# Single fp32 products in place of three fp32r products, for two small matrix products of a sequence layer

**Trace summary.** The page is one execution under the profiler, slowest core; times in us unless marked ns, Lnnn a source line. Parts: engine busy times, 40 slices in busy tenths (PEclk is TensorE's granted clock), DMA queues, the critical chain, the costliest instruction groups (busy, mean ns, idle before and its releaser), DMA issues.

```text
span 284.3 us, 4478 instructions
## 1 busy us (share of the span) xinstructions
PE 246.4 (87%) x1525; PEld 182.6 (64%) x1526; DVE 180.0 (63%) x482; ACT 116.4 (41%) x267; POOL 89.9 (32%) x80
## 2 busy tenths in 40 slices
PE   8289989986979767959889999999999999999850
PEld 3268856865577645424666777787777777777650
DVE  3699998798789986895933544444334444444284
ACT  3347678664325545514203333222333333323343
POOL 1589500592343340010057533333223330000013
PEclk9759999996999995968999999999999999999995
DMA  7950000019400022001024866566665664200004
GB/s 210 367 166 0 2 1 1 0 9 387 197 0 0 3 74 74 0 0 40 0 53 127 267 198 185 181 196 190 176 172 176 188 189 148 76 0 2 1 4 144
DMA packets 14641, 29.88 MB, mean 105 GB/s; under 512 B 2976, under 2 KB 8992, under 8 KB 14624
## 3 DMA queue, kind: packets, MB, share of 16 engines
q1 hardware_dynamic: 13088, 24.42, 26.1%
q0 software_dynamic: 1536, 5.24, 6.9%
HBM read 27.30 MB, written 2.36 MB: 104 GB/s over the span
## 4 chain that ended last, share of the span: by engine, by line
PE 58%; DVE 29%; ACT 5%; issue 4%; DMA 2%; SPq 1%; POOL 0%; DVEq 0%; ACTq 0%
PE bank L1262 22%; PE bank L1234 7%; PE bank L1252 7%; DVE cv_sb L754 4%; PE bank L1125 4%; PE bank L1114 3%; DVE st L674 3%; PE bank L1244 3%; PE bank L1223 3%; DVE sp_sb L774 2%; DVE nmr L690 1%; PE bank L1073 1%; DMA w_full<-in_w_in 1%; PE bank L1061 1%; DVE cv_sb L815 1%
## 5 line engine op out<-in xcount | busy, mean ns | idle before, releaser
L1262 PEld LDWEIGHTS bank<-y_parts,hot 128*128 128x128 f32 x480 | 58.9, 188 | 11.5 <-issue 11.2
L1262 PE MATMUL bank<-y_parts,hot 128*128 128x256 f32 x480 | 65.1, 288 | 0.0
L429 POOL DMA_INDIRECT sz_sb<-xf_rows,tok_u x32 | 36.4, 1138 | 69.0 <-DVE gate L991 48.5
L996 DVE TENSOR_SCALAR hot<-c_sb 128x1024 fp32r<-128x1024 f32 x32 | 24.2, 755 | 30.8 <-PE bank L1262 30.8
L642 ACT ACTIVATE sz_sb<-bank 128x128 f32<-128x128 f32 x32 | 8.9, 278 | 71.3 <-PE bank L1234 71.3
L981 DVE SCALAR_TENSOR_TENSOR y_parts<-bank,gate_s,y_parts 128x256 fp32r<-128x256 f32 x32 | 15.5, 484 | 29.0 <-ACT y_parts L630 29.0
L1061 PE MATMUL bank<-xT_high,w_high 128*128 128x512 f32 x56 | 23.7, 422 | 1.6 <-DVE xT_low L739 1.6
L1063 PE MATMUL bank<-xT_high,w_low 128*128 128x512 f32 x56 | 23.1, 413 | 0.0
L1062 PE MATMUL bank<-xT_low,w_high 128*128 128x512 f32 x56 | 23.0, 410 | 0.0
L754 DVE SCALAR_TENSOR_TENSOR cv_sb<-xi_sb,ch_sb,cv_sb 128x512 f32<-128x512 f32 x21 | 22.1, 1051 | 0.7
L1234 PE MATMUL bank<-ring,sz_sb 128*64 128x128 f32 x256 | 21.0, 285 | 0.0
(11 more groups left out here) (161 smaller groups left out, 452.4 us busy)
## 6 DMA issues: line engine op xcount, KB each, us to landing
ring<-in_w_exp SPq DMA_DIRECT2D x32, 512.0 KB, 3.7
w_full<-in_w_in SPq DMA_DIRECT2D x7, 256.0 KB, 5.4
x_sb<-in_x SPq DMA_DIRECT2D x4, 256.0 KB, 3.9
xf_rows<-xn_sb SPq DMA_DIRECT2D x2, 512.0 KB, 2.9
out_x<-x_sb SPq DMA_DIRECT2D x4, 256.0 KB, 2.2
wh_sb<-in_w_h2i SPq DMA_DIRECT2D x1, 512.0 KB, 6.8
wo_sb<-in_w_out SPq DMA_DIRECT2D x1, 512.0 KB, 7.6
su_sb<-in_w_su SPq DMA_DIRECT2D x1, 512.0 KB, 7.3
```

The lines of the kernel that those rows point to most:

```text
L429: pool.indirect_dma_start(out=xg[:, j % RING, :], out_offset=None, in_=xf_dram, in_offset=bass.IndirectOffsetOnAxis(ap=tok_u[:, j:j + 1], ...
L996: v.tensor_scalar(hot[:, q % HOTS, :], token_no, tokf[:, bass.ds(it * RING + q, 1)], None, ALU.is_equal).then_inc(hot_ready, 1)
L1262: ins = t.matmul(total[i], hot[:, q % HOTS, P * i:P * (i + 1)], y_parts[:, q % 2, part, :], start=False, stop=False)
```

**Old kernel.**

- time, median of 3 runs: 284.77 us
- span of the profiled execution, core 0: 284.3 us
- mean granted TensorE clock: 0.934
- busy: PE / DVE / ACT / POOL: 246.4 / 180.0 / 116.4 / 89.9 us
- chain that ended last, by engine: PE 58%, DVE 29%, ACT 5%, issue 4%, DMA 2%
- PE busy of 65 to 75 us, granted clock there: 8.49 us, 0.66
- PE busy of 75 to 84.7 us, granted clock there: 7.91 us, 1.00
- DVE busy of 84.7 to 98 us: 12.87 us of 13.3

**Computes.**

```python
def attn(x, w_norm, W_in, w_conv, dt_bias, A_log, W_h2i, W_out):
    xn = rmsnorm(x) * w_norm
    z, xi, dt, Bm, Cm = split(xn @ W_in.T)
    xi = silu(causal_conv(xi, w_conv))           # 4 taps, per channel
    dt = softplus(dt + dt_bias)
    dA = exp(dt * -exp(A_log))
    u = (dt * mean_of_head(xi))[..., None] * Bm
    # scan over the tokens: h = dA_t * h + u_t ; y_t = sum(h * C_t, axis=-1)
    y = einsum('blh,ih->bli', y, W_h2i)          # the spread
    y = y * silu(z)
    return einsum('bli,di->bld', y, W_out) + x   # the mix

x = x + layernorm(attn(layernorm(x), ...))
x = x + layernorm(shared_expert_and_64_routed_experts(layernorm(x), ...))
```

**Modification.** Spread and mix are one fp32 matmul per pair of operands, on the unsplit buffers. Gone are the high and low buffers of both weights, of the scan's product `c` and of the gated channels `cv`, the instructions that fill them on GpSimd, ScalarE and VectorE, and their semaphores. What waited for the splits waits for the operands themselves.

```diff
@@ GpSimd
-            for n, (full, high, low, loaded) in enumerate(((wh_sb, wh_high, wh_low, wh_loaded),
-                                                           (wo_sb, wo_high, wo_low, wo_loaded))):
-                pool.wait_ge(loaded, 16)
-                g.tensor_copy(high[:], full[:]).then_inc(mixw_high_ready, 1)
-                pool.wait_ge(mixw_high_ready, n + 1)
-                g.tensor_tensor(out=low[:], in0=full[:], in1=high[:].bitcast(F32), op=ALU.subtract)\
-                    .then_inc(mixw_ready, 1)
...
-            mixed_low(0, 0, CI)
-            mixed_low(1, 0, 2)
@@ ScalarE
-                if h:
-                    c_high_part(0, 0)
-                    c_high_part(0, 1)
...
-            cv_high_part(0, 0, 2)
-            c_high_part(1, 0)
-            cv_high_part(0, 2, CI)
-            c_high_part(1, 1)
...
-            cv_high_part(1, 0, 1)
             root(var, group(0))
             root(var, group(1))
-            cv_high_part(1, 1, 2)
             normalise(xl_sb, rows(xn_sb), 0, 3, ln_ready)
-            cv_high_part(1, 2, CI)
@@ VectorE
             convolve(1, 1)
-            c_low_part(0, 0)
-            c_low_part(0, 1)
             convolve(1, 2)
...
                 gate(1, 3, CI)
-                mixed_low(2)
-                mixed_low(3)
                 x1_stats(0)
...
             gate(0, 2, CI)
-            c_low_part(1, 0)
             scan(1, 1)
-            c_low_part(1, 1)
@@ TensorE, spread
-                pe.wait_ge(c_low_ready, R * (h + 1))
+                pe.wait_ge(hc_ready, R * (h + 1))
...
-                        t.matmul(bank[b][:], wh_high[:, r, cc], xT_high[:, r, tt], start=(r == 0), stop=False)
-                        t.matmul(bank[b][:], wh_high[:, r, cc], xT_low[:, r, tt], start=False, stop=False)
-                        ins = t.matmul(bank[b][:], wh_low[:, r, cc], xT_high[:, r, tt],
-                                       start=False, stop=(r == R - 1))
+                        ins = t.matmul(bank[b][:], wh_sb[:, r, cc], c_sb[:, r, tt], start=(r == 0), stop=(r == R - 1))
@@ TensorE, mix
-                    if h and c >= 2:
-                        pe.wait_ge(cv_low_late, c - 1)
-                    else:
-                        pe.wait_ge(cv_low_ready, CI * h + c + 1)
+                    pe.wait_ge(gated_ready, CI * h + c + 1)
...
-                        t.matmul(o, cv_high[:, c, tt], wo_high[:, c, :], start=(c == 0), stop=False)
-                        t.matmul(o, cv_high[:, c, tt], wo_low[:, c, :], start=False, stop=False)
-                        ins = t.matmul(o, cv_low[:, c, tt], wo_high[:, c, :], start=False, stop=(c == CI - 1))
+                        ins = t.matmul(o, cv_sb[:, c, tt], wo_sb[:, c, :], start=(c == 0), stop=(c == CI - 1))
...
-            pe.wait_ge(mixw_ready, 1)
+            pe.wait_ge(wh_loaded, 16)
             spread(0, 0, 2)
...
-            pe.wait_ge(mixw_ready, 2)
+            pe.wait_ge(wo_loaded, 16)
             mix(0)
```

More of the change, by code:

```diff
@@ L105, in program @@
             pass
-        with nc.sbuf_tensor("cv_low", [P, CI, T], F32R) as cv_low:
-            pass
         hot = sb("hot", [P, HOTS, T], F32R)
@@ L116, in program @@
         xT_low = sb("xT_low", [P, KD, T], F32R)
-        with nc.sbuf_tensor("cv_high", [P, CI, TAPS - 1 + T], F32R) as cv_high:
-            pass
         xi_sb = sb("xi_sb", [P, CI, TAPS - 1 + T])
@@ L127, in program @@
         w_high = sb("w_high", [P, KD, NPROJ * P], F32R)
[L129 to L136, removed]
+        wh_sb = sb("wh_sb", [P, R, DI])
+        wo_sb = sb("wo_sb", [P, CI, D])
         gw_sb = sb("gw_sb", [P, KD, E])
@@ L243, in program @@
         pool_link = sem("pool_link")
[L244 to L250, removed]
         xs_ready = sem("xs_ready")
@@ L528, in leave @@
                 a.activation(dst, bank[4 + n % 4][:], func).then_inc(ready, 1)
[L530 to L541, removed]
             for h in range(2):
@@ L776, in scan @@
                 v.tensor_tensor(c_sb[:, r, s], sp_sb[:, r, s], c_sb[:, r, s], ALU.mult).then_inc(hc_ready, 1)
[L778 to L783, removed]
             def finish_dt(h):
@@ L830, in x1_stats @@
                 stats(rows(x_sb), g)
[L832 to L837, removed]
             def leave_transposed(h, first):
```

**Estimate beforehand.** A relay between VectorE and TensorE sets the end up to the last mix; behind it the order is fixed. The last mix comes 7 us earlier, less half a microsecond for slips: 278.2 us, between 275.3 and 281.8 us.

**Outcome.** Faster: a run takes 2.9% less time than it did.

The changed kernel takes 276.13 us, the median of 4 runs (275.40 to 277.54); the kernel before beside it took 284.49 us. The ratio is 0.9705, 95% interval 0.9655 to 0.9755: 8.4 us less, against 6.6 us forecast.

The account below looks back on a forecast made before the run.

Parts of the forecast that it names:

- The path from VectorE to TensorE: Up to the last mix at about 98 us, a relay between VectorE and TensorE was claimed to set the end.
- The schedule in the prediction: Projections end at 61 us, second-half scans 74, mix 0 from 71 to 77.3, spread 1 to 84.4, mix 1 to 91.5.
- The price of fp32 on TensorE: Each spread 7.1 us and each mix 7.2 us, against about 5.7 us with three products; some 6 us more in all.
- the prediction's 7 us: VectorE takes the last mix at about 90.5 to 91.5 us instead of 97.97, counted as a gain of 7 us.
- the half microsecond taken off for slips: An allowance of half a microsecond subtracted from the 7 us gained at the last mix.
- The danger named: Gaps before mix 0 lower TensorE's clock; 21 us of fp32 products run at half speed, costing some 20 us; slower: 0.04.

**Why the prediction was right, and where its sizes were off.**

The two products are the spread (16 heads to 512 channels) and the mix (512 channels to 256 features); each is made for the first half of the tokens (spread 0, mix 0) and for the second (spread 1, mix 1), and VectorE takes up the last results of mix 1 behind its layer-norm work: the last mixes. `c` is the scan's product, which the spread reads. Before, each was the sum of three products of high and low parts, stored in fp32r, the rounded form of fp32; splitting an operand into its parts is the split.

**The main cause is not the product but GpSimd's splitting of the two weights, which slowed VectorE.** With these splits alone taken out of the kernel before, the time fell from 284.43 to 277.69 us, 6.1 us by the measured ratio of 0.9785; with them alone put back into the changed kernel, as passes whose result nothing reads, it rose from 276.13 to 281.69 us. While they run, three convolution steps of VectorE take 7.0 us; without them, 2.33 us. The prediction had said this. No other engine waits for these passes: they end at 32.56 us, and the first product that needs a split weight starts at 66.51 us.

The Trainium skill, page "SBUF — State Buffer", section "Who interferes with whom", says that a VectorE instruction with two SBUF inputs contends with a GpSimd instruction that reads SBUF. The trace agrees: the step with two tensors takes 2.35 us each (7.04 / 3) beside GpSimd and some 0.78 us (2.33 / 3) alone.

**The other splits and the slower products nearly cancel.** With the weight splits gone and three fp32r products kept, dropping the splits of `c` and of the gated channels as well took the kernel from 277.69 to 272.23 us, 5.3 to 5.5 us. The fp32 products of the changed kernel (276.13 us) then cost 3.1 us by the ratios, 3.9 us by the medians. So the change is a gain of about 12 us by splits that are gone, half of it and a little more the weights', less 3 to 4 us by slower products.

**The path from VectorE to TensorE was right, with one entry that came out by luck.** The schedule in the prediction put the end of the projections at 61 us, of the second half's scans at 74, of mix 0 at 77.3, of spread 1 at 84.4 and of mix 1 at 91.5. The trace has 60.5, 74.0, 77.0, 83.9 and 90.8. But it let mix 0 run from 71 to 77.3 us, 6.3 us for work that it had itself priced at 7.2 us. Mix 0 took 7.26 us, and ended on schedule only because it began at 69.72 us, 1.3 us early.

**The price of fp32 on TensorE was a little high.** The prediction took 7.1 us for a spread and 7.2 us for a mix, from other fp32 products of the kernel; they cost 6.87 and 6.90 us. With three fp32r products on the unsplit operands instead, spread 1 and mix 1 cost 5.50 and 5.66 us. The prediction counted some 6 us more on TensorE for all four; at the end of the kernel the price is 3 to 4 us. That fits the traces, in which mix 0, spread 1 and mix 1 together take 21.0 us in fp32 and 17.4 us in fp32r, while spread 0 costs little: in fp32 its first piece ends at about the time of VectorE's last convolution (64.0 and 63.9 us), and VectorE waits 0.64 us for its second.

The Trainium skill, page "FP8 and Floating Point Precision", section "TensorE Precision Notes", says that true fp32 makes four passes through the array. If an fp32r product is one pass, the trace agrees nearly: a 512-column fp32 product costs 6.87 / 8 = 0.86 us and an fp32r one 5.50 / 24 = 0.23 us, 3.7 times as much.

**Forecast (6.6 us) and measurement (8.4 us) lie 1.8 us apart.** Four small sizes add up, all to the same side. Mix 0 ended 0.3 us before its schedule; the projections, which the prediction moved by 1.4 us, moved by 2.0 us (their last product starts at 60.24 us, 62.20 before), and spread 0 follows them at once, at 60.48 us. Spread 1 and mix 1 took 13.8 us and not 14.2. VectorE takes the last mixes 1.1 us before mix 1 ends, where the prediction's 7 us had about 0.5. And the half microsecond taken off for slips was not needed: behind the last mixes the kernel took 185.8 us after and 186.3 us before.

**Whether the parts of the gain overlap is not shown.** At the last mixes, single traces give 7.0 us for the weight splits alone gone (97.97 to 90.96 us), 4.1 us for the changed kernel with them put back (93.88 us), and 8.3 us for both, as if 2.8 us were counted twice. Each of the two does shorten the wait of 3.9 us ahead of spread 0, to 0.77 us and to nothing. But the measured times add up: 6.1 us (ratio 0.9785) and 2.0 us (0.9929) make 8.1 us, and both together give 8.4 us. The trace of the kernel before, from which all three are counted, is a long execution (some 286 us, for a median of 284.4 us); the first 12 products of its spread took 5.4 us at half clock, and 4.4 us behind the same wait in the trace with the mix alone changed.

**The danger named, that TensorE's clock falls and the fp32 products run at half speed, did not come.** The granted clock is 1.00 from 28 to 84.7 us after, and was 0.66 between 65 and 75 us before. TensorE has no gap there now: it is busy for 9.91 of those 10 us.

**What stays open.** The mix changed alone, with both weights still split, took 283.12 us, 1.3 us less. It fits that GpSimd's subtraction of the gated channels no longer lengthens VectorE's scan (2.00 to 1.28 us), and that TensorE pays for it; but the two were not measured apart. The spread was not changed alone, nor the splits of `c` taken out alone. How much of the remaining slowing by GpSimd's own convolution (VectorE's steps beside it still take 3.55 us for three) reaches the end was not tried.

**What to carry to other kernels.**

Work that nobody waits for can still be on the path: look at what the engine beside it does in those microseconds, and compare the same instruction inside and outside the stretch (7.04 against 2.33 us here). When a split is dropped for a slower product, count the two sides apart, since the slower product may be the smaller item (3 to 4 us against about 12 us), and a version that drops the split and keeps the cheap product shows what is left. Add up gains from the times of many runs: single traces here made two parts look as if they overlapped by 2.8 us, where the times add up to within 0.3 us.

**What the runs showed of the hardware that was not expected.**

TensorE stood idle for 3.9 us ahead of spread 0 and was then granted half the clock, the level of 1.2 GHz, for the whole first piece: 0.50 from 66.5 to 72 us. In another trace, behind the same wait, the 12 products of that piece took 4.4 us in place of 5.4 us, so the low clock did not last equally long in the two. After a wait of 0.77 us in the same place it was granted 1.00. GpSimd's slowing of VectorE is not only for two-tensor steps: the single-tensor first step of a convolution took 1.25 us beside GpSimd's cast and 0.47 us alone.
